# Expert choice by batches, gathered expert tiles, gates under the last turn, and stacks in pieces of four heads

**Profile.** One profiled execution on the slowest core, in us unless ns is written; L12 is line 12 of the kernel. 1 busy time (PEld: TensorE's weight loads), 2 busy tenths in 40 slices (PEclk: granted clock), 3 DMA queues, 4 the chain that ended last, 5 costly groups with the idle time before them and its releaser, 6 DMA issues.

```text
span 931.8 us, 15977 instructions
## 1 busy us (share of the span) xinstructions
PE 762.5 (82%) x5531; PEld 385.9 (41%) x5531; DVE 556.9 (60%) x1335; ACT 467.5 (50%) x912; POOL 426.9 (46%) x601
## 2 busy tenths in 40 slices
PE   3488898999999998788768858989898989888860
PEld 1224343434343443344333425555555555454430
DVE  4234636353535343367879847778887876775326
ACT  1366666666666655511344434555545544554651
POOL 4454444444444344435456843544545353423325
PEclk9689999999999999895778879999999988999975
DMA  3996955555555555326022153252534324222133
GB/s 80 123 156 74 183 69 69 69 69 69 69 68 68 68 70 68 43 99 152 4 40 51 36 131 103 66 119 75 106 124 96 104 69 100 93 96 93 65 91 90
DMA packets 78256, 79.69 MB, mean 86 GB/s; under 512 B 9511, under 2 KB 70929, under 8 KB 78176
## 3 DMA queue, kind: packets, MB, share of 16 engines
q1 hardware_dynamic: 75040, 73.66, 42.2%
q0 software_dynamic: 2272, 4.22, 1.6%
q10 hardware_dynamic: 864, 0.79, 0.8%
HBM read 13.37 MB, written 9.34 MB: 24 GB/s over the span
## 4 chain that ended last, share of the span: by engine, by line
PE 52%; DVE 15%; issue 11%; POOL 9%; ACT 8%; SPq 3%; DMA 1%; ACTq 0%; POOLq 0%; DVEq 0%
PE av_er L771 8%; PE ring_mr_pv L990 6%; PE ring_mr_pv L755 6%; DVE ffn_stack L1573 4%; PE misc L1044 4%; PE misc L1036 4%; PE av_er L971 3%; PE misc L809 3%; PE misc L796 3%; PE ring_mr_pv L949 3%; PE misc L817 2%; PE ring_mr_pv L945 2%; ACT squares_experts L1093 2%; DVE parts_rows L1612 2%; SPq L676 2%
## 5 line engine op out<-in xcount | busy, mean ns | idle before, releaser
L1093 ACT ACTIVATE squares_experts<-ring_mr_pv 128x512 f32<-128x512 f32 x320 | 186.4, 602 | 150.3 <-PE ring_mr_pv L755 147.2
L1197 ACT ACTIVATE q_stack_probs<-av_er 128x512 f32<-128x512 f32 x320 | 174.7, 592 | 90.1 <-PE av_er L971 88.9
L1573 DVE TENSOR_REDUCE ffn_stack<-ring_mr_pv 128x1 f32<-128x512 f32 (+3 forms) x352 | 206.7, 633 | 18.8 <-PE ring_mr_pv L949 16.7
L1748 POOL TENSOR_SCALAR_AFFINE_SELECT squares_experts<-squares_experts 128x640 f32<-128x640 f32 (+2 forms) x192 | 86.6, 483 | 194.0 <-ACT squares_experts L1093 194.0
L755 PE MATMUL ring_mr_pv<-q_stack_probs,k_stack_tiles 96*128 96x512 bf16 (+3 forms) x512 | 118.7, 308 | 11.6 <-DMA q_stack_probs<-parts_rows 11.6
L945 PE MATMUL ring_mr_pv<-mask,ident_b 64*128 64x128 bf16 (+2 forms) x704 | 111.2, 259 | 9.6 <-DVE ffn_stack L1573 8.1
L1845 POOL TENSOR_SCALAR_AFFINE_SELECT q_stack_probs<-q_stack_probs 128x512 f32<-128x512 f32 x128 | 82.7, 672 | 66.2 <-ACT q_stack_probs L1197 65.7
L771 PE MATMUL av_er<-squares_experts,v_ones_stack 128*32 128x512 f32 (+3 forms) x1024 | 98.8, 459 | 6.1 <-POOL squares_experts L1748 6.1
L1870 POOL DMA_INDIRECT expert_out<-sg_tile_out,squares_experts x39 | 39.4, 1011 | 134.4 <-DVE sg_tile_out L1628 132.7
L755 PEld LDWEIGHTS ring_mr_pv<-q_stack_probs,k_stack_tiles 96*128 96x128 bf16 x512 | 42.1, 100 | 118.0 <-ACT squares_experts L1093 52.8
L809 PE MATMUL misc<-xnT_tanh,ffn_stack 128*128 128x512 f32 x96 | 52.3, 626 | 15.7 <-DVE ffn_stack L1298 13.8
(11 more groups left out here) (209 smaller groups left out, 1389.4 us busy)
## 6 DMA issues: line engine op xcount, KB each, us to landing
k_stack_tiles<-squares_experts SPq DMA_DIRECT2D x39, 578.0 KB, 3.3
q_stack_probs<-parts_rows SPq DMA_DIRECT2D x96, 128.0 KB, 4.6
k_stack_tiles<-parts_rows SPq DMA_DIRECT2D x90, 128.0 KB, 6.8
sorted_rows<-nobody SPq DMA_DIRECT2D x1, 2515.5 KB, 21.2
squares_experts<-sorted_rows SPq DMA_DIRECT2D x39, 64.5 KB, 3.1
prep_project<-prep_project SPq DMA_DIRECT2D x36, 64.0 KB
ffn_stack<-prep_project SPq DMA_DIRECT2D x36, 64.0 KB
x_all<-L_attn_hidden_states SPq DMA_DIRECT2D x8, 256.0 KB, 9.4
```

What stands on the lines that cost most here:

```text
L1093: nc.scalar.activation(squares[:, c % 2, slot], ring[:, n % RING], ACT.Square)\
L1197: nc.scalar.activation(probs[:, u % 2, group_at(n)].rearrange("p h q -> p (h q)"), er[:, n % ER], ACT.Exp, scale=EXP_SCALE).then_inc(exp_d ...
L1573: nc.vector.tensor_reduce(maxima[:, i, h0:h0 + heads], mr[:, (MB * b + n) % MR, 0:heads * keys].rearrange("p (h k) -> p h k", h=heads), AX ...
L1748: g.affine_select(out=view, in_=view, compare_op=ALU.is_ge, fill=0.0, base=0, pattern=pattern, channel_multiplier=-1).then_inc(masked1.sem, 1)
```

**Starting point.**

| what | before |
|---|---|
| median of 3 runs | 930.84 us (929.48 to 931.06) |
| profiled execution, its own time / its span | 933.6 us / 931.8 us |
| TensorE busy | 762.5 us, 82% of the span |
| VectorE, ScalarE, GpSimd busy | 556.9, 467.5, 426.9 us |
| mean granted TensorE clock | 0.914 |
| indirect stores of expert tiles on GpSimd (39) | 1011 ns each |
| stack transfers of the first part, 128 KB each | 4.6 us (q), 6.8 us (k), issue to landing |
| chain that ended last | TensorE 52%, VectorE 15%, issue 11%, GpSimd 9%, ScalarE 8% |

**Task.**

```python
xn = layernorm(x)
s  = L0_attn(xn)            # A = (q k^T)^2, causal; o = A v / (sum A + eps); o @ Wo
g  = silu(L0_ffn(xn))       # int weights, silu(gate) * up, down
x  = x + s * g
xn = layernorm(x)
s  = L1_attn(xn)            # low-rank q, kv; rope; softmax(q k^T) v; Wout + bout
# L1_ffn: top-1 of 8 experts
ms = mean(xn * xn); z = xn * rsqrt(ms + eps) * rms_w
scores = softmax(z @ gate_w.T); e = argmax(scores)
y  = (silu(z @ W1[e] + b1[e]) @ W2[e] + b2[e]) * max(scores)
x  = x + s * silu(y)
```

**Modification.** Choice by batches: in the first part each batch gets its root-mean-square (five small GpSimd operations), its logits, choice, one-hot, score and running counts two turns behind its attention; a small pair of fp32 matmuls gives each token its rank within its expert, and four indirect transfers of GpSimd write token numbers into a list per expert in DRAM. The normalised rows go to DRAM in batch order. At the seam only a short table is left. Each expert tile then loads its piece of the list, and GpSimd gathers its rows with an indirect transfer, where before the sorted rows were loaded by a plain one. Tiles start at step 32 of turn 0 instead of step 26 of turn 1 and end 34 steps sooner. In the last turn the outputs are read back, with the tanh on ScalarE, the gates on VectorE and the additions on GpSimd spread over its steps; the last batch alone is finished behind its projection, in two halves. Each stack transfer of the first part becomes two of four heads, the first scores wait for the first half of the first stacks alone, and the load of batch 2 is issued later. Loading of expert weights per tile is as before. Core of the diff:

```diff
-STACK_IN = 2 * PARTS * 16
+STACK_IN = 4 * PARTS * 16
-FIRST_TILE, LAST_TILE = STEPS + 26, STEPS * B - 10
-FETCH_FROM = 21
-TX, TH, TM, TY = 0, 2, 4, 6
+FIRST_TILE, LAST_TILE = 32, STEPS * (B - 1) - 4
+TABLE_AT, FETCH_FROM = 14, 21
+LIST, GATHER, TX, TH, TM, TY = -10, -5, 0, 2, 4, 6
+Y_AT, Y_TANH_AT = 8, 10
...
# SyncE: stacks
-                    for r, part in enumerate(order):
-                        sp.dma_start(dst[FD * r:FD * r + FD, GH * g:GH * g + GH, :], parts[:, i, part, g, :])\
-                            .then_inc(stack1_in[g].sem, 16)
+                    for half in range(2):
+                        for r, part in enumerate(order):
+                            sp.dma_start(dst[FD * r:FD * r + FD, GH * g + 4 * half:GH * g + 4 * half + 4, :],
+                                         parts[64 * half:64 * half + 64, i, part, g, :]).then_inc(stack1_in[g].sem, 16)
...
-                if t == -1 and step == 9:
-                    load_x(2)
...
                 if t == 0 and step == 2:
+                    load_x(2)
                     load_small()
...
# TensorE: first scores; rank of each batch's tokens
-                if slot == 0 and c % 2 == 0:
-                    wait_for(pe, stack1_in[c // 2], b, STACK_IN - 1)
+                if slot == 0 and c < 2 and b == 0:
+                    pe.wait_ge(first_in[c], STACK_IN // 2)
+                elif slot == 0 and c % 2 == 0:
+                    stacked(pe, b, c // 2)
...
+                pe.matmul(bank[:, 0:NB * E], before[:], onehot[:, NB * b:NB * b + NB].rearrange("p n e -> p (n e)"),
+                          start=True, stop=False, skip_group_check=True)
+                last = pe.matmul(bank[:, 0:NB * E], ones[:], cum[:, b % 2].rearrange("p n e -> p (n e)"), start=False,
+                                 stop=True, skip_group_check=True)
...
# VectorE: choice of a batch, in twelve steps
+                if batch(t - 2) and step in CHOICE_STEPS:
+                    choose(t - 2, len(LOGIT_STEPS) + CHOICE_STEPS.index(step))
...
# GpSimd: root mean square, running counts, list; then the gather of a tile's rows
+                if RMS_AT <= step < RMS_AT + 5 and batch(t - 1):
+                    root_mean_square(t - 1, step - RMS_AT)
+                if CUM_AT <= step < CUM_AT + NB and batch(t - 2):
+                    add_up(t - 2, step - CUM_AT)
+                if PLACE_AT <= step < PLACE_AT + NB and batch(t - 2):
+                    place(NB * (t - 2) + step - PLACE_AT)
...
+                g.indirect_dma_start(token_list, bass.IndirectOffsetOnAxis(ap=pos[:, n:n + 1], axis=0),
+                                     token[:, n:n + 1], None).then_inc(listed, 16)
...
-                g.indirect_dma_start(sorted_rows, bass.IndirectOffsetOnAxis(ap=pos[:, n:n + 1], axis=0),
-                                     to_sort[:, n % SRING], None).then_inc(sorted_in[n % SRING], 16)
...
+                for k in tiles_at(t, step, GATHER):
+                    gather_tile(k)
...
+                g.indirect_dma_start(tile_in[:, k % IN_RING], None, rows,
+                                     bass.IndirectOffsetOnAxis(ap=tile_tok[:, k % IN_RING:k % IN_RING + 1], axis=0),
+                                     bounds_check=B * T - 1, oob_is_err=False).then_inc(tile_in_done[k % IN_RING], 16)
...
# SyncE: rows out, a tile's piece of the list, outputs read back and stored in the last turn
+                if batch(t - 1) and step == ROWS_AT + 1:
+                    write_rows(t - 1)
...
+                for k in tiles_at(t, step, LIST):
+                    fetch_list(k)
+                if t == B - 1 and Y_AT <= step < Y_AT + B:
+                    load_y(step - Y_AT)
+                if t == B - 1:
+                    for b in gates_at(step, 4):
+                        write_out(b)
...
# ScalarE: tanh of one group of 128 rows at a time
+                if t == B - 1:
+                    for m in range(B * NB):
+                        if y_tanh_step(m) == step:
+                            tanh_y(*divmod(m, NB))
...
# VectorE: gates in the last turn, the last batch behind it
+                if t == 0 and TABLE_AT <= step < TABLE_AT + 4:
+                    (table_tiles, table_ends, table_experts, table_rows)[step - TABLE_AT]()
+                if t == B - 1:
+                    for b in gates_at(step, 1):
+                        combine(b)
+                    for b in gates_at(step, 2):
+                        if b < B - 1:
+                            times_s(b)
+                if t == B and step == 1:
+                    combine(B - 1)
+                    ready_last()
...
-            for b in range(B):
-                combine(b)
...
-            for b in range(B):
-                add(b)
```

More of the change, by code:

```diff
@@ L124, in first_events @@
                 if step == at]
+    if batch(t - 2) and step == RANK_AT:
+        out.append(("rk", t - 2, 0))
     return out
@@ L190, in tiles_at, with y_tanh_step, gates_at @@
     return [k for k in range(TILES) if tile_step(k) + after == t * STEPS + step]
[L193 to L199, removed]
+def y_tanh_step(m):
+    return Y_TANH_AT + m * (STEPS - 1 - Y_TANH_AT) // (B * NB - 1)
+def gates_at(step, after):
+    return [b for b in range(B) if y_tanh_step(NB * b + NB - 1) + after == step]
 def weighed(t, step):
@@ L317, in program @@
         xn2T_all = sb("xn2T_all", [P, B, T])
-        moments_all = sb("moments_all", [P, B, NB, 2])
         scale2_all = sb("scale2_all", [P, B, NB])
-        logits_raw = sb("logits_raw", [P, B * NB, E])
+        onehot = sb("onehot", [P, B * NB, E])
+        cum = sb("cum", [P, 2, NB, E])
+        score = sb("score", [P, B * NB])
+        pos = sb("pos", [P, B * NB], I32)
+        logits, shifted, expd, pick, spread = (sb(name, [P, NB, E]) for name in ("logits", "shifted", "expd", "pick", "spread"))
+        top, first, rank, esum = (sb(name, [P, NB]) for name in ("top", "first", "rank", "esum"))
+        rms = sb("rms", [P, 5, NB])
+        eighths = sb("eighths", [P, E])
+        before = sb("before", [P, P])
+        ones = sb("ones", [P, P])
         ident = sb("ident", [P, P])
@@ L401, in program @@
         experts = r_squares.take([P, E, W_COLS])
-        tile_in = r_squares.take([P, IN_RING, ROW])
+        tile_in = r_squares.take([P, IN_RING, D])
         tileT = r_squares.take([D, P])
         probs = r_q.take([P, 2, KH, KH, P])
[L405 to L410, removed]
         w_tile = r_k.take([P, TRING, W_COLS])
@@ L484, in program @@
         stack1_in = [count(f"stack1_in{g}", STACK_IN) for g in range(2)]
+        first_in = [sem(f"first_in{half}") for half in range(2)]
         scores1_done = count("scores1_done", STEPS)
@@ L498, in program @@
         rstd2_step = count("rstd2_step", 2)
-        moments_kept = count("moments_kept", 1)
+        rms_step = count("rms_step", 5)
+        rows_done = count("rows_done", NB)
+        rows_written = sem("rows_written")
         xn2_done = count("xn2_done", NB)
         xn2T_done = count("xn2T_done", 1)
-        lg_done = count("lg_done", 1)
+        choice = count("choice", CHOICE_OPS)
+        exp_logits_done = count("exp_logits_done", 1)
+        cum_step = count("cum_step", NB)
+        listed = sem("listed")
+        table = sem("table")
         wT_done = count("wT_done", 3)
@@ L1112, in stack_first_keys @@
                 wait_for(act, part3_done, 0, 1)
-                for r, part in enumerate(K_PART):
-                    act.dma_start(k_stack1[FD * r:FD * r + FD, 0:GH, :], parts[:, 1, part, 0, :])\
-                        .then_inc(stack1_in[0].sem, 16)
+                for half in range(2):
+                    for r, part in enumerate(K_PART):
+                        act.dma_start(k_stack1[FD * r:FD * r + FD, 4 * half:4 * half + 4, :],
+                                      parts[64 * half:64 * half + 64, 1, part, 0, :]).then_inc(first_in[half], 16)
             def tanh_gate(b, u):
@@ L1148, in first_step @@
                     square(t, step)
+                if batch(t - 2) and step == EXP_AT:
+                    exp_logits(t - 2)
                 if batch(t + 1):
@@ L1435, in first_step @@
                     gate_f(t)
+                if t == 1 and step == 4:
+                    dve.wait_ge(masks_done, 12)
+                    nc.vector.tensor_scalar(eighths[:], number[:, 0:E], 1.0 / E, None, ALU.mult).then_inc(eighths_done, 1)
                 if t == 1 and step in SMALL_AT:
@@ new lines, in finish_last @@
+            def finish_last():
+                b, half = B - 1, NB // 2
+                bank = misc_wait(dve, "s", b, 0).rearrange("p (n d) -> p n d", n=NB)
+                dve.wait_ge(last_ready, 3)
+                for part in range(2):
+                    rows_now = slice(half * part, half * (part + 1))
+                    nc.vector.tensor_tensor(y_tanh[:, b, rows_now], bank[:, rows_now], y_tanh[:, b, rows_now], ALU.mult)\
+                        .then_inc(last_ready, 1)
```

(25 more changed lines are left out.)

500 lines of the change are left out of this document (267 added, 233 removed).

**Predicted.** TensorE was taken to bound the kernel, so only gaps on it count: 18 (tail) + 20 (routing) + 5 (start) - 8 (new work) = 35 us gained, so 896 us, range 878 to 914.

**Outcome.** The edit cost 5.7% of the run time.

The kernel became slower: 981.98 us, the median of four runs (980.34 to 987.59), against 930.36 us for the kernel before on the same chip (four runs, 929.48 to 931.06). The ratio is 1.0566, with a 95% interval of 1.0521 to 1.0611. The profiled execution after took 983.05 us; its span is 981.3 us against 931.8 before, 49.5 us more.

The account below looks back on a forecast made before the run.

Parts of the forecast that it names:

- the tail: After the last attention step: seven of eight batches' gates move under the last turn; 26 us become about 8, 18 gained.
- the routing between the parts: At the seam: scan, long table and sort go; only the last batch and a short table stay; 20 us gained.
- the start: First scores wait 11.56 us for the stack; half lands sooner, but TensorE soon waits for other engines; 5 us gained.
- new work in the first part: Each batch gets two small matmuls, nine small GpSimd operations and four indirect transfers; 1 us a batch, 8 in all.
- Expert tiles move from the last turn to the first ones: Second part: expert tiles run in the first turns instead of the last; counted as nothing.
- fits into VectorE's idle time: First part: the choice by batches fits into VectorE's idle time, leaving the last batch and a short table at the seam.
- the way to the other side: Stacks: half-size pieces cost as much issue, holding scores 5 us in each of 16 groups; near 976 us; slower 0.05.

**Why the prediction was wrong.**

The prediction said 896 us, from 878 to 914; it was 981.98. It summed a gain of 18 us in the tail, 20 in the routing between the parts and 5 at the start, against 8 us of new work in the first part.

**The main cause** of the slowdown is that TensorE waits for the rows of the expert tiles: the seven turns of the second part took 35.2 us more, with 34.7 us of TensorE's time in waits for gathered rows, where it waited 3.0 us for loaded ones before. Some other waits there became shorter, and 10.7 of the 35.2 us are longer busy time of TensorE, at a mean granted clock of 0.88 instead of 0.94. Issuing the lists and gathers some steps earlier from the third tile on, and nothing else, gave 25 of the 35.2 us back and took the kernel from 982 to 964 us. The second cause is the ranking and listing of each batch in the first part, 18.3 us of the 24.3 lost there: with both left out in seven of eight batches the kernel took 963.5 us, though the waits for gathered rows were still there (34.0 us, with tiles that gather few rows). Together with 9.8 us at the seam and 2.4 at the start they outweigh the 22.2 us won in the tail: 35.2 + 24.3 + 9.8 + 2.4 - 22.2 = 49.5 us, the difference of the two profiled spans.

**The step that failed first: "Expert tiles move from the last turn to the first ones, which I count as nothing."** It counted where the tiles run and not how their rows now come. A plain load became a chain: SyncE loads the tile's list when its queue reaches it (behind stack copies of 0.7 us each), the list lands 2.0 us later at best (2.1 in the median, 5.8 at worst), GpSimd issues the gather when its own queue reaches it (1 us, behind the row splitting of a later batch and the send of an earlier tile), the rows land 2.2 to 6.8 us after that issue starts. The places of five steps between list and gather and five between gather and use held that only when neither queue was late; TensorE, which is in order too, paid the rest, up to 7.7 us at a time. The Trainium skill's page "DMA: Bandwidth & Descriptors" (section "Anatomy of one DMA — SWDGE (gpsimd) path") puts the fixed cost of a GpSimd transfer at about 2.0 us, mostly the receipt of the write. The trace agrees for the fastest gather, 2.2 us; its median of 2.8 and its 6.8 us at the worst lie above.

**The second: the choice "fits into VectorE's idle time", with 1 us a batch for the rest.** VectorE indeed had the room. The cost came on other engines: the two small matmuls wait for counts that GpSimd has behind its row splitting, 6.4 us in six turns and up to 1.2 at a time, and they take one place in a rotation of two banks. An undisturbed turn grew by 1.9 us (44.6 to 46.5), which makes 13 us in seven turns where 8 were counted for all eight batches. In the last of the seven turns two of the list's transfers stand among GpSimd's masks, and TensorE waits 6.2 us for a mask there instead of 3.7. The rest, some 10 us, lies in the three turns that held a fall of the granted clock, of which the longest took 54.7 us instead of 45.7: the clock was at the 1.2 GHz level for 17 us between 70 and 390 us, before for 6.8. Without the ranking and the list the clock's mean is back at 0.99 and the seven turns take 326.7 instead of 345.0 us. Moving the ranking by three steps only handed its wait to a transpose behind it in the rotation (1.99 us there); with it one step later, in a kernel with whole stacks and earlier gathers, undisturbed turns took 45.8 us, but six turns of the first part still 290.7 us against 291.1. The runs took the matmuls and the list's transfers away together; but for the last turn, how the 18.3 us divide between them was not tried.

**The third: 20 us were counted for the routing between the parts, and the seam became 9.8 us longer.** TensorE's dips at 460 and 480 us were seen before the change and put down to the routing. That reading was right: the chain that ended last ran through VectorE's choice and scan from 464 us and through GpSimd's sort from 482 us, and both went. What was left out is SyncE's queue ahead of them, in which the loads of the expert weights stand before the first softmax stacks. Eight of these loads took 16.4 us to issue against 11.0 before, and the first stack let TensorE go on 54.7 us after the last down projection instead of 47.4: 7.3 of the 9.8 us. The dips came back with other causes: at 470 us (4.19 of 10 us busy) TensorE waits 5.7 us for that stack, at 520 us (5.02 busy) 5.0 us for the rows of the first expert tile, and the first three tiles now run in the seam. Why the loads took longer to issue was not tried and stays open.

**The start** was given 5 us of gain and lost 2.4. The first scores did come 8.4 us sooner, on half a stack. But the change also loads the third batch later, VectorE then waits 10.97 us for it, and the first masked product comes 3.2 us later than before. With that load put back alone the product started at 44.49 instead of 54.24 us; and still the kernel took 991.08 us, as the lead was lost within three turns at a lower clock (0.94 from 70 to 390 us, against 0.97).

**What was right.** The tail: 18 us were counted, 22.2 came, because all but one batch's gates moved under the last turn as predicted. And the way to the other side that was named, stack pieces that cost as much issue time as whole stacks, had its first half right: 0.6 us each, at either size. But its price of 5 us in each of 16 groups did not come: with whole stacks put back the undisturbed turn stayed at 46.5 us, and with the ranking left out it was 44.8 us with pieces and with whole stacks alike. The time it forecast, 976 us, lay near the one measured for another reason.

**What to carry to other kernels.**

A load that becomes a list load and an indirect gather is two landings and two in-order queues: give it its lead from the latest time that either queue reaches it, and count it as a wait of the consumer until the trace shows slack. A small operation put between the work of an engine that is nearly full costs its wait for the slowest of its inputs, and it costs its place in any rotation of buffers; moving it may only move the wait. Before a gap is counted as won, ask what stands in the other queues once its cause is gone.

**What the runs showed of the hardware.**

- The granted clock fell more often with little added work. With the ranking, the list and the other new work in turns of 46 us it was at the 1.2 GHz level three times between 70 and 390 us, 17 us in all; before it was there once, for 6.8 us. Which wait brings a fall isn't shown: waits of up to 1.2 us stood in the turns before too (at the gate and up matmuls of the feed-forward, 14 times in seven turns), all at the full clock. The same first part, identical in its program, took 345.0 us at a mean clock of 0.97 in one execution, 351.5 us at 0.96 in another and 364.5 us at 0.94 in a third.
- Halving a transfer did not halve its issue: 0.59 us on SyncE in the median for 64 KB and 0.60 to 0.61 for 128 KB. The landing came sooner: 2.6 us in the median for the pieces, 4.6 and 6.8 us for the whole query and key stacks.
- An indirect transfer of 128 rows takes about 1.03 us of GpSimd's own time, and lands 2.2 to 6.8 us after its issue starts.
- VectorE's normalisation of four groups, 1.10 us before, took 2.25 us after, with GpSimd's two-input additions running at the same time (the one at 359.58 us took 1.25 us). The Trainium skill's "GPSIMD Engine Reference", section "1. Specifications", says that GpSimd shares its memory interfaces with VectorE, with contention for some kinds of VectorE instructions. The trace agrees, and gives a size. In the kernel before, a copy of 128x8 stood in this place; it took 1.09 us in the six turns in which it started beside such an addition, ending 0.03 us after it, and 0.16 us in the two turns without. That copy is gone after the change, and one of the four operations of the normalisation takes 1.17 us beside the addition in its stead, where those with GpSimd idle take 0.34. Timeline of GpSimd and VectorE, the kernel before:

```profile
334.50 1.16 POOL L1737 TENSOR_TENSOR parts_rows<-prep_project,parts_rows 128x512 bf16<-128x512 f32 x1
334.59 1.09 DVE L1360 COPY moments_all<-mean_var 128x8 f32<-128x8 f32 x1
```
